# Row-tiled float32 sums, four operands a row, and lookups made one step ahead in a recommender's interaction tower

### Which function is being tuned?

```python
def cin(x0, W0, W1):                    # x0: 512 samples x 39 fields x 16
    h, outs = x0, []
    for W in (W0, W1):                  # 128 outputs each
        Wr = W[:, :, 0].reshape(Hout, 39, Hk)
        h = einsum('bfd,bqd,hfq->bhd', x0, h, Wr)
        outs.append(h)
    return sum(concatenate(outs, axis=1), axis=2)     # over d

e = stack([tbl_f[ids[:, f]] for f in range(39)], axis=1)   # 39 embedding lookups
h = concatenate([cin(e, W0, W1), dense_ctx], axis=1)       # 256 + 16
h = relu(h @ W_top1 + b_top1)           # 512
h = relu(h @ W_top2 + b_top2)           # 256
y = h @ W_top3
```

### Which lines change?

The five operands a row become four, placed by another list of quadruples, so the second half of the operands needs one matmul instead of two and its copy reads an operand of the first half. The sums are no longer split into high and low float32r parts: they are float32 matmuls, each over 64 of the 128 partitions, two row tiles into two PSUM banks. `diag` is made by VectorE with one masked multiply from PSUM (`spread_rows`) instead of a high part, a low part and eight DMAs a block, and the samples of `stack` and `h1_sb` are laid outermost. The low part of the turned layer is dropped. The one-hot tiles lie in a ring of ten, four more are made in the head, and the others one step ahead of their matmuls, which move to the middle of the step. The squares' low parts are taken by a per-partition mask.

```diff
-OPERANDS = 5
-HALVES = (((0, 2), (1, 2), (0, 1)), ((0, 4), (3, 4), (0, 3)))
+OPERANDS = 4
+HALVES = (((0, 2), (1, 2), (0, 1)), ((0, 3), (1, 3), (2, 3)))
...
-LOOKUPS = {0: [(1, 0), (1, 1), (1, 2)], 1: [(1, u) for u in range(3, HOT)],
-           2: [(2, u) for u in range(HOT)],
-           3: [(3, u) for u in range(4)], 4: [(3, u) for u in range(4, HOT)]}
-RING = 3
+MADE = {0: [(1, 4), (1, 5), (1, 6)], 1: [(2, 0), (2, 1), (2, 2), (2, 3), (2, 4)],
+        2: [(2, 5), (2, 6), (3, 0), (3, 1), (3, 2)], 3: [(3, 3), (3, 4), (3, 5), (3, 6)]}
+LOOKED_UP = {0: MADE[0], 2: MADE[1], 3: MADE[2][:2], 4: MADE[2][2:] + MADE[3]}
+TAKEN_OUT = {0: 1, 3: 2, 4: 3}
+IN_HEAD = [(1, 0), (1, 1), (1, 2), (1, 3)]
+RING = 10
...
-        stack = [sb(f"stack{i}", [P, D, BLOCK], BF16) for i in range(2)]
+        stack = [sb(f"stack{i}", [P, BLOCK, D], BF16) for i in range(2)]
...
-                nc.vector.transpose(stack[k % 2][:],
+                nc.vector.transpose(stack[k % 2][:].rearrange("p b d -> p d b"),
                                     parts[k % CHUNK_BLOCKS][:].rearrange("p c d -> p d c")) \
...
-            def take_rows_lo(n, k):
-                dve.wait_ge(rows_hi_ready, n + 1)
...
-            def take_h1t_lo(n):
...
+            def spread_rows(n, k):
+
+                dve.wait_ge(rows_done, n + 1)
+                if n > 1:
+                    dve.wait_ge(sums_done, SUMS * (n - 1))
+                rows = emb_rows_ps[:, None, :].broadcast_to([P, PER_TILE, GROUPS * SLOTS])
+                mine = masks_sb[:, 0:PER_TILE, None].broadcast_to([P, PER_TILE, GROUPS * SLOTS])
+                nc.vector.tensor_tensor(diag[k % 2][:], rows, mine, ALU.mult).then_inc(diag_ready, 1)
...
             def keep_outer(n, k, h, first):
...
+                else:
+                    act.wait_ge(product_ready, 4 * n + 1)
+                copy(kept[k % 2][:, 1 + h, :], outer_ps[:, h, :]).then_inc(outer_ready, 1)
...
-                for a in range(2 * h, 2 * h + 2):
+                for a in ((0, 1), (2,))[h]:
...
-                    out_ = sums_ps[:, 0:GROUP * SLOTS]
-                    hi, lo = (diag[k % 2][:, :, s, g, :] for s in range(2))
-                    nc.tensor.matmul(out_, h1t_hi[:, g, :], hi, start=True, stop=False)
-                    nc.tensor.matmul(out_, h1t_lo[:, g, :], hi, start=False, stop=False)
-                    nc.tensor.matmul(out_, h1t_hi[:, g, :], lo, start=False, stop=True) \
-                        .then_inc(sums_done, 1)
-                    between(g)
+            def sums_of(k, phase, out_):
+
+                for g in range(2):
+                    for r in range(ROW_TILES):
+                        rows = slice(64 * r, 64 * r + 64)
+                        cols = slice((2 * phase + g) * SLOTS, (2 * phase + g + 1) * SLOTS)
+                        last = nc.tensor.matmul(
+                            out_[r][:, g * PER_TILE * SLOTS:(g + 1) * PER_TILE * SLOTS],
+                            h1t[rows, 2 * phase + g, :], diag[k % 2][rows, :, cols], start=True, stop=True)
+                        if g:
+                            last.then_inc(sums_done, 1)
...
+                for phase in range(2):
+                    if phase:
+                        pe.wait_ge(sums_ready, SUMS * n + 2)
+                    sums_of(k, phase, [sums_ps[:, i, 0:SUM_COLS] for i in range(2)])
+                    between(phase)
...
-                def between(g):
-                    if g == 0:
+                def between(phase):
+                    if phase == 0:
                         layer_hi(n, 1, False)
                         if mlp:
                             top1(c, 1)
-                    elif g == 1:
                         layer_lo(n, 1)
+                        for c_, u in LOOKED_UP.get(n, ()):
+                            look_up(c_, u)
                         some_z2(1)
-                    elif g == 2:
+                    else:
                         if not last:
                             place_rows(n + 1, k + 1)
...
                 layer_squares(n)
-                for c_, u in LOOKUPS.get(n, ()):
-                    look_up(c_, u)
```

More of the change, by code:

```diff
@@ L43 @@
 TILES = 2 * PER_HALF
-HI_HI, LO_HI, HI_LO = slice(0, 64), slice(64, 96), slice(96, P)
-GROUP = P // D
-GROUPS = BLOCK // GROUP
+GROUPS = 4
+ROW_TILES = 2
+PER_TILE = P // ROW_TILES // D
+SUMS = 4
+PER_SUM = BLOCK // SUMS
+SUM_COLS = PER_SUM * SLOTS
 CHUNK_BLOCKS = 4
@@ L131, in dlrm_cin_tower @@
         squares_hl = sb("squares_hl", [P, COLS], F32R)
[L132 to L137, removed]
+        h1_sb = sb("h1_sb", [P, BLOCK, D], F32)
+        h1t = sb("h1t", [P, GROUPS, H], F32)
+        masks_sb = sb("masks_sb", [P, PER_TILE + 2], F32)
+        diag = [sb(f"diag{i}", [P, PER_TILE, GROUPS * SLOTS], F32) for i in range(2)]
         sums = sb("sums", [P, 2, SLOTS, CHUNK], F32)
@@ L182, in dlrm_cin_tower @@
         gathered = [sem(f"gathered{i}") for i in range(CHUNK_BLOCKS)]
-        diag_placed = [sem(f"diag_placed{i}") for i in range(2)]
         y_stored = sem("y_stored")
@@ L231, in part, with group, last_sums @@
             return parts[k % CHUNK_BLOCKS][:, s * PER_QUAD:(s + 1) * PER_QUAD, :]
-        def last_sums(g):
-            return (sums_ps, h1_ps, turn_ps, sums_ps)[g][:, 0:GROUP * SLOTS]
+        def group(t, g):
+            return t[:].rearrange("p b d -> p (b d)")[:, g * P:(g + 1) * P]
+        def last_sums(i):
+            return (sums_ps[:, 0], sums_ps[:, 1], h1_ps, turn_ps)[i][:, 0:SUM_COLS]
         def last_top1(m):
-            return outer_ps[:, m, 0:CHUNK]
+            return (outer_ps[:, 0], outer_ps[:, 1], outer_ps[:, 2], sums_ps[:, 0])[m][:, 0:CHUNK]
         def last_top2(m):
@@ L246, in dlrm_cin_tower @@
         last_z2 = h1_ps[:, 0:CHUNK]
-        last_y = sums_ps[0:1, 0:CHUNK]
+        last_y = sums_ps[0:1, 1, 0:CHUNK]
         def copy_sums_args(k, c, g, ps):
-            at = (k % CHUNK_BLOCKS) * BLOCK + g
-            return (sums[:, c % 2, :, at:at + BLOCK - GROUPS + 1:GROUPS],
-                    ps.rearrange("p (b f) -> p f b", b=GROUP))
+            to = sums[:, c % 2].rearrange("p f (s g r j) -> p f s r g j", g=2, r=ROW_TILES, j=PER_TILE)
+            return (to[:, :, k % CHUNK_BLOCKS * 2 + g // 2, g % 2],
+                    ps.rearrange("p (g j f) -> p f g j", g=2, j=PER_TILE))
         block = ctx.enter_context(nc.Block())
@@ L297, in _ @@
             sp.dma_start(w1_sb[:], w1).then_inc(w1_loaded, DMAS_IN)
[L299 to L314, removed]
+            for n in range(CHUNK_BLOCKS, BLOCKS):
+                place_hot(n, n)
             sp.wait_ge(top_free, CHUNKS + 1)
@@ L402, in _ @@
             dve.wait_ge(w0_step, 3)
-            nc.vector.tensor_copy(w0_hi[LO_HI, TILES, :], w0_lo[LO_HI, TILES, :]) \
+            dve.wait_ge(select_loaded, 3 * DMAS_IN)
+            nc.vector.scalar_tensor_tensor(w0_hi[:, TILES, :], w0_hi[:, TILES, :].bitcast(F32),
+                                           masks_sb[:, PER_TILE + 1:PER_TILE + 2], w0_ab_sb[:, TILES, :], ALU.mult, ALU.add) \
                 .then_inc(w0_step, 1)
@@ L433, in multiply @@
                     dve.wait_ge(middle_ready, n + 1)
+                else:
+                    dve.wait_ge(outer_done, 2 * n + 2)
                 if not first:
                     dve.wait_ge(lo_ready, 4 * (n - 1) + 2 * h + 2)
[L436 to L441, removed]
+                others = kept[k % 2]
+                second = outer_ps[:, 1 + h:2 + h, :]
+                nc.vector.tensor_tensor(products[h][:, PIECES[0], :], second.broadcast_to([P, 2, COLS]),
+                                        others[:, 0:2, :], ALU.mult).then_inc(product_ready, 1)
+                nc.vector.tensor_tensor(products[h][:, 2, :], second[:, 0, :] if h else others[:, 0, :],
+                                        others[:, 1 + h, :], ALU.mult).then_inc(product_ready, 1)
             def take_lo(n, h, first):
@@ L455, in split_squares @@
                 dve.wait_ge(squares_ready, 2 * (n + 1))
-                nc.vector.tensor_tensor(squares_hl[HI_LO], squares[HI_LO],
-                                        squares_hl[HI_LO].bitcast(F32), ALU.subtract) \
+                nc.vector.scalar_tensor_tensor(squares_hl[:], squares_hl[:].bitcast(F32), masks_sb[:, PER_TILE:PER_TILE + 1],
+                                               squares[:], ALU.mult, ALU.add) \
                     .then_inc(squares_split, 1)
-            def take_rows_lo(n, k):
-                dve.wait_ge(rows_hi_ready, n + 1)
-                rows = [emb_rows[k % 2][:, s].rearrange("p g f -> p (g f)") for s in range(2)]
-                nc.vector.tensor_tensor(rows[1], emb_rows_ps, rows[0].bitcast(F32), ALU.subtract) \
-                    .then_inc(rows_lo_ready, 1)
-            def take_h1t_lo(n):
[L468 to L471, removed]
+            def spread_rows(n, k):
[5 more added lines that the diff above has]
```

(192 more changed lines are left out.)

35 lines of the change are left out of this document (9 added, 26 removed).

### What did one profiled run look like?

One profiled execution on the slowest core, in us unless ns is written; L12 is line 12 of the kernel. 1 busy time (PEld: TensorE's weight loads), 2 busy tenths in 40 slices (PEclk: granted clock), 3 DMA queues, 4 the chain that ended last, 5 costly groups with the idle time before them and its releaser, 6 DMA issues.

```text
span 266.6 us, 4190 instructions
## 1 busy us (share of the span) xinstructions
PE 217.9 (82%) x1424; PEld 171.5 (64%) x1424; DVE 193.7 (73%) x281; ACT 176.5 (66%) x332; POOL 135.6 (51%) x132
## 2 busy tenths in 40 slices
PE   0545842948949769499999999999999999999996
PEld 0232521636636547278788787878787787889994
DVE  2884966986796869858989978898987789871200
ACT  2933624774736827568898887888888788886303
POOL 3777877777787777874777865776000000000000
PEclk9975975695986968989999999999999999999999
DMA  6641871100111010110101110111100000000000
GB/s 211 190 98 18 281 300 17 21 7 11 34 25 17 9 32 9 18 25 5 33 15 29 22 21 19 19 28 14 28 13 19 9 18 15 10 25 3 2 0 0
DMA packets 14937, 11.14 MB, mean 42 GB/s; under 512 B 8451, under 2 KB 13955, under 8 KB 14788
## 3 DMA queue, kind: packets, MB, share of 16 engines
q1 hardware_dynamic: 10100, 8.36, 10.5%
q0 software_dynamic: 4096, 1.06, 4.4%
q10 hardware_dynamic: 720, 1.46, 1.7%
HBM read 7.88 MB, written 0.01 MB: 30 GB/s over the span
## 4 chain that ended last, share of the span: by engine, by line
PE 61%; DVE 20%; ACT 7%; issue 6%; DMA 5%; SPq 1%; ACTq 0%; DVEq 0%
PE top_ps L868 8%; PE h_ps L818 8%; PE h_ps L819 8%; DVE one_hot L361 6%; PE outer_ps L807 6%; PE h_ps L825 6%; DVE stack L425 5%; PE sums_ps L855 4%; PE h_ps L1000 3%; PE sums_ps L857 3%; PE sums_ps L856 3%; PE top_ps L894 2%; ACT products_hi L541 2%; PE turn_ps L841 2%; DVE products L438 2%
## 5 line engine op out<-in xcount | busy, mean ns | idle before, releaser
L326 POOL DMA_INDIRECT emb<-table,rows_sb x128 | 135.4, 1058 | 49.2 <-issue 37.3
L449 DVE TENSOR_TENSOR products_lo<-products,products_hi 128x1024 fp32r<-128x1024 f32 x64 | 58.8, 956 | 11.1 <-ACT products_hi L541 11.1
L541 ACT ACTIVATE products_hi<-products 128x1024 fp32r<-128x1024 f32 x64 | 52.6, 849 | 7.1 <-DVE products L438 7.1
L541 ACT ACTIVATE sums<-sums_ps 128x320 f32<-128x320 f32 x61 | 45.6, 748 | 14.9 <-PE sums_ps L857 14.9
L438 DVE TENSOR_TENSOR products<-outer_ps,kept 128x1024 f32<-128x1024 f32 x32 | 38.8, 1212 | 17.9 <-ACT kept L541 15.6
L818 PE MATMUL h_ps<-products_hi,w_hi 128*128 128x512 f32 x96 | 43.3, 451 | 0.6 <-ACT products_hi L541 0.6
L819 PE MATMUL h_ps<-products_hi,w_lo 128*128 128x512 f32 x96 | 39.6, 412 | 0.0
L868 PEld LDWEIGHTS top_ps<-sums,w_sb 128*128 128x128 f32 x234 | 29.9, 194 | 4.1 <-issue 2.5
L868 PE MATMUL top_ps<-sums,w_sb 128*128 128x128 f32 x234 | 31.8, 281 | 0.9 <-issue 0.9
L807 PE MATMUL outer_ps<-stack,select_sb 128*128 128x512 bf16 x64 | 24.0, 467 | 8.2 <-DVE dense_hl L528 6.6
L825 PE MATMUL h_ps<-products_lo,w_hi 128*128 128x512 f32 x96 | 28.2, 402 | 0.7 <-DVE products_lo L449 0.7
(11 more groups left out here) (116 smaller groups left out, 323.5 us busy)
## 6 DMA issues: line engine op xcount, KB each, us to landing
diag<-emb_rows SPq DMA_DIRECT2D x128, 20.0 KB
w_sb<-w SPq DMA_DIRECT2D x1, 2496.0 KB, 11.2
emb<-table,rows_sb POOLq DMA_INDIRECT x128
wtop_sb<-wtop SPq DMA_DIRECT2D x2, 512.0 KB, 3.8
parts<-hot_sb SPq DMA_DIRECT2D x48, 7.0 KB
hot_all<-rows_dram SPq DMA_DIRECT2D x1, 672.0 KB, 6.4
sums<-hot_table ACTq DMA_DIRECT2D x1, 464.0 KB, 4.3
sums<-w_ab ACTq DMA_DIRECT2D x1, 448.0 KB
```

What stands on the lines that cost most here:

```text
L326: nc.gpsimd.indirect_dma_start(emb[k][:, j, :], None, table, bass.IndirectOffsetOnAxis(ap=rows_sb[:, n, j:j + 1], axis=0),).then_inc(gathe ...
L449: nc.vector.tensor_tensor(products_lo[h][:, tiles, :], products[h][:, tiles, :], products_hi[h][:, tiles, :].bitcast(F32), ALU.subtract).t ...
L541: return nc.scalar.activation(out_, in_, ACT.Copy)
```

### How long did it take before?

| | |
|---|---|
| median of 3 runs | 268.33 us (268.19 to 268.42) |
| profiled execution | 268.42 us, span 266.6 us |
| TensorE matmuls busy | 217.9 us, 82% |
| VectorE busy | 193.7 us, 73% |
| ScalarE busy | 176.5 us, 66% |
| GpSimd (gathers) busy | 135.6 us, 51% |
| the chain that ended last | PE 61%, DVE 20%, ACT 7%, issue 6%, DMA 5% |

### Did it help?

Slower: a run takes 1.1% more time than it did.

The changed kernel takes 270.82 us (270.59 to 271.62) against 268.26 us for the kernel before in the same rounds: ratio 1.0108, 95% interval 1.0076 to 1.0139. It is slower, and 15 us above the top of the predicted range. The profiled execution spans 268.8 us.

What follows compares the result with a forecast made beforehand. It took VectorE and TensorE waiting for each other to bound steps 2 to 4, and TensorE itself after about 120 us. 268.3 less 12 us for lookups and 8 us for TensorE's work gave 248 us, range 240 to 256.

Steps and rivals of the forecast that it cites:

- lookups made a step ahead: One-hot tiles made a step early: 4.3, 2 and 5 us gained in steps 2 to 4, about 12 us in sum.
- TensorE's work: One operand matmul fewer and cheaper sums save 0.8 to 1.4 us a step; 0.75 credited over eleven steps, 8 us.
- the slower case: Float32 sums at 0.4 us each and a strided stack write slowing the transpose give 277 us; chance of slower 0.03.
- 1.5 less 0.5: Before step 2: about 1.5 us gained in step 1, about 0.5 us lost to four tiles made in the head.
- the wait of the two engines for each other: In steps 2 to 4 VectorE and TensorE wait for each other, with 2.16 us idle before VectorE's multiply in step 2.
- eight float32 sums: Per step, eight 160-column matmuls at 0.15 us replace twelve sums (1.8 us): 1.2 us in sequence, 0.6 if row tiles overlap.

### Why was the prediction wrong?

The main cause of the slower time is the layout that VectorE's transpose writes. With the samples outermost it writes single bf16 elements 32 bytes apart, and one transpose takes 2.39 us instead of 1.11. The changed kernel takes 270.8 us. With the same transpose writing runs of four neighbouring samples, and no other work different, it takes 254.3 us; the kernel before with single elements written 32 bytes apart (the hopping write) takes 284.0 us instead of 268.9.

- **Step that failed: the transpose was left at its old price.** The sum had two gains, 12 us for lookups made a step ahead and 8 us for TensorE's work, and no term for the write's new stride. The stride stood only in the sentence on the slower case, at a chance of 0.03, and had no price even there: the 1.4 us a step of that sentence are eight sums at 0.4 us less twelve at 0.15. It cost 16.5 us. The diff showed it plainly: a contiguous write became a rearranged one. Every row of the transpose before belonged to the contiguous write, so its 1.11 us was no bound for the new one, and in the kernel before 13 of the 16 transposes stood in full on the chain of waits that ended last.
- **Why 20.4 us of longer transposes cost 16.5.** Each step needs the transposed block before TensorE can make its next operands, so the transpose lies in a loop of TensorE's last sums, ScalarE's copy, VectorE's small operations, transpose and operands. In one 15 us stretch TensorE fell from 14.82 us busy to 13.26. From step 5 on, against the kernel with runs of four, three of every four steps are longer by nearly the whole 1.28 us (1.2 to 1.35), and the fourth by 0.2 us only (12.47 us against 12.24): with runs of four one transpose in four is not on the chain of waits, which there passes through the dense layers' matmuls.
- **Lookups: about 12 us gained was right in size.** With the old lookups (tiles made and looked up at the end of the same step) put back in the kernel with runs of four, the time rises from 254.3 to 266.5 us, 12.2 us. Of the terms, steps 2 to 4 took 14.0, 13.1 and 12.0 us against 18.2, 15.2 and 16.3 with the old lookups, so 4.2, 2.1 and 4.3 us less where 4.3, 2 and 5 were counted. The steps ahead of them gave 0.5 us where 1.5 less 0.5 was counted, and step 5 gave 2.7 us (12.2 against 14.9) where nothing was counted. That profiled run, 268.05 us, was the slowest of nine, so its steps add up to more than 12.2 us. The sum had only the wait of the two engines for each other; the granted clock rose too, from 0.81 to 0.91 over steps 2 to 4, and how much of the gain that is stays open.
- **TensorE's work: 8 us was mis-sized; all of the change but lookups and stride brings 2.4 us.** The prediction put eight float32 sums at 0.6 to 1.2 us a step. A row of the chain, ten float32 matmul records of 128 columns in 1.21 us, was read as ten matmuls of 0.12 us. A float32 matmul leaves two records here: the second layer's line has 234 records for 117 matmuls (39 fields, three chunks). One therefore takes 0.24 us. Estimated from that by columns, 160 of them would take 0.30 us, eight 2.4 us one after another. Measured in the kernel with runs of four (chain of waits), four sums take 0.74 to 0.79 us, so the two row tiles do overlap, but a step pays 1.53 us where 0.6 to 1.2 was estimated:

```profile
154.70 0.74 PE sums_ps L832 x8
155.44 0.43 PE h_ps L800
155.87 0.23 PE h_ps L801
...
158.17 0.79 PE sums_ps L832 x8
```

Besides, the first matmul behind the first four sums takes 0.43 us instead of 0.23, which it did not do before:

```profile
168.03 0.15 PE sums_ps L857
168.18 0.24 PE h_ps L818
```

So the sums' path is 1.53 + 0.20 = 1.73 us against 12 x 0.15 = 1.8, and one operand matmul of about 0.22 us is the visible gain of a step. The steady steps show no more: 11.83 us with runs of four against 11.98 before, 0.15 us a step where 0.75 was credited. This split is read from the chains; the sums were not tried alone.
- **Without the hopping write the change gives 254.3 us**, inside the predicted range of 240 to 256 us, but 6 us above its centre, as the term for TensorE's work was mis-sized by 5.6 us.

The Trainium skill bears on the cause. Its page "Vector Engine (DVE) Microarchitecture Reference", section "Measured stream behaviour on trn2", says, of streams of 4-byte elements, that a port streams at full rate only when its consecutive elements come in short runs of neighbouring words, and that single-element stepping slows a write alone. This case's traces agree that runs matter: 1.115 us with 8-byte runs against 2.388 us with single elements. That page of the Trainium skill asks for runs of at least two 4-byte words; here runs of one such word (two bf16) already took 1.120 us against 1.110 for contiguous rows, and for this transpose the measurement decides.

### What carries over to other kernels?

When a diff gives an operation a new access pattern, its old duration is no longer a row for it: price that operation first, above all if it stands on the chain in every step. A layout wanted for one consumer may still be had with short runs kept together; here four samples side by side gave the row tiles their order and the transpose its old speed, worth 16.5 us. And count a line's records against the matmuls that the code issues before dividing a duration by them.

### What did the runs show of the hardware?

- VectorE's 128x512 bf16 transpose takes 1.11 us with contiguous 64-byte rows, 1.12 us with runs of two or four elements, and 2.39 us with single elements 32 bytes apart in the destination. Its source was read at a 32-byte step in all of them, so no run here shows what that step costs.
- ScalarE's copy of 320 sums from PSUM took 0.75 us when it wrote single float32 values four apart, and 0.44 us when it wrote runs of four or eight. In the change, 18.9 of the 21.8 us that ScalarE's busy time fell by are these copies; how much of the time this carries was not tried alone.
- A float32 matmul leaves two records in these profiles: 234 records for 117 matmuls of the second layer, 0.12 us each.
- TensorE's granted clock fell to 0.50 of full speed, its 1.2 GHz level, behind a stretch in which it was busy for 0.37 of 4 us (108 to 112 us, runs of four with the old lookups).
- One 15 us window can mislead. With the hopping write put into the kernel before, TensorE was busy for 14.57 us from 165 to 180 us, against 14.82, in a kernel that is 15.1 us slower. From 120 to 250 us it was busy for 119.6 of 130 us, against 127.3, and waited 9.4 us for the transpose, against 1.5.
